# Feed-forward with block quantisation: a second slot in the quantiser of the inner activations, and the rounding of a tile moved behind the maximum of the next

## The diff under test

The quantiser of the inner gets two slots for quotient and scale. In the step of tile t VectorE now issues rounding and whole of tile t-1 after the maximum of t and before the exponent of t; the low part of the transposed inner (`ve_turn`) comes after the exponent. GpSimd restores tile t-1 behind the division of tile t and ahead of its work on the input pair. After the last pass VectorE and GpSimd do this for the last tile. Ahead of the passes the maximum of input pair 1 moves behind the second weight chunk and the first input's low part.

```diff
-    def __init__(self, nc, ctx, tag, width, over, at=None):
+    def __init__(self, nc, ctx, tag, width, over, at=None, slots=1):
...
-        self.n = n
-        self.top, self.scale, self.inverse = sb("top", [P, n]), sb("scale", [P, n]), sb("inverse", [P, n])
-        self.quot, self.power = sb("quot", [P, width]), sb("power", [P, width])
-        self.over = over if over is not None else sb("over", [P, width])[:]
+        self.n, self.slots = n, slots
+        self.top, self.inverse, self.scale = sb("top", n), sb("inverse", n), sb("scale", slots, n)
+        self.quot, self.power = sb("quot", slots, width), sb("power", width)
+        self.over = over if over is not None else sb("over", width)[:]
...
-    def ve_scales(self, ve, t, src):
+    def ve_scales(self, ve, t, src, slot=0):
         ve.tensor_reduce(self.top[:], self.blocks(src), X_AXIS, ALU.max, apply_absolute_value=True).then_inc(self.chain, 1)
         ve.wait_ge(self.chain, 2 * t + 1)
-        if not (isinstance(t, int) and t == 0):
-            ve.wait_ge(self.restored, t)
-        ve.tensor_scalar(self.scale[:], self.top[:], 1.0 / FP8_MAX, FP8_EPS, ALU.mult, ALU.max).then_inc(self.chain, 1)
+        if not (isinstance(t, int) and t < self.slots):
+            ve.wait_ge(self.restored, t - self.slots + 1)
+        ve.tensor_scalar(self.scale[:, slot], self.top[:], 1.0 / FP8_MAX, FP8_EPS, ALU.mult, ALU.max).then_inc(self.chain, 1)
         ve.wait_ge(self.chain, 2 * t + 2)
-        ve.reciprocal(self.inverse[:], self.scale[:]).then_inc(self.scaled, 1)
-
-    def pool_quotient(self, pool, t, src):
+        ve.reciprocal(self.inverse[:], self.scale[:, slot]).then_inc(self.scaled, 1)
+
+    def pool_quotient(self, pool, t, src, slot=0):
         pool.wait_ge(self.scaled, t + 1)
-        pool.tensor_tensor(self.blocks(self.quot[:]), self.blocks(src), self.spread(self.inverse[:]),
+        pool.tensor_tensor(self.blocks(self.quot[:, slot]), self.blocks(src), self.spread(self.inverse[:]),
                            ALU.mult).then_inc(self.quotients, 1)
 
-    def ve_power(self, ve, t):
+    def ve_power(self, ve, t, slot=0):
         ve.wait_ge(self.quotients, t + 1)
-        ve.tensor_single_scalar(self.power[:].bitcast(I32), self.quot[:].bitcast(I32), EXPONENT,
+        ve.tensor_single_scalar(self.power[:].bitcast(I32), self.quot[:, slot].bitcast(I32), EXPONENT,
                                 ALU.bitwise_and).then_inc(self.powers, 1)
...
-    def ve_round(self, ve, t):
+    def ve_round(self, ve, t, slot=0):
         ve.wait_ge(self.magics, t + 1)
-        ve.scalar_tensor_tensor(out=self.quot[:], in0=self.over, scalar=MAGIC_LEAST, in1=self.quot[:], op0=ALU.add,
+        ve.scalar_tensor_tensor(out=self.quot[:, slot], in0=self.over, scalar=MAGIC_LEAST, in1=self.quot[:, slot], op0=ALU.add,
                                 op1=ALU.add).then_inc(self.rounded, 1)
 
-    def ve_whole(self, ve, t):
+    def ve_whole(self, ve, t, slot=0):
         ve.wait_ge(self.rounded, t + 1)
-        ve.scalar_tensor_tensor(out=self.quot[:], in0=self.quot[:], scalar=MAGIC_LEAST, in1=self.over, op0=ALU.subtract,
-                                op1=ALU.subtract).then_inc(self.wholes, 1)
-
-    def pool_restore(self, pool, t, out):
+        ve.scalar_tensor_tensor(out=self.quot[:, slot], in0=self.quot[:, slot], scalar=MAGIC_LEAST, in1=self.over,
+                                op0=ALU.subtract, op1=ALU.subtract).then_inc(self.wholes, 1)
+
+    def pool_restore(self, pool, t, out, slot=0):
         pool.wait_ge(self.wholes, t + 1)
-        pool.tensor_tensor(self.blocks(out), self.blocks(self.quot[:]), self.spread(self.scale[:]),
+        pool.tensor_tensor(self.blocks(out), self.blocks(self.quot[:, slot]), self.spread(self.scale[:, slot]),
                            ALU.mult).then_inc(self.restored, 1)
...
-        qi = TileQuantizer(nc, ctx, "oi", FFN, over_ps[:])
+        qi = TileQuantizer(nc, ctx, "oi", FFN, over_ps[:], slots=2)
...
         def ve_scales_i(ve, t, at):
             ve.wait_ge(inner_done, 2 * t + 2)
-            qi.ve_scales(ve, t, inner[:, at])
+            qi.ve_scales(ve, t, inner[:, at], at % 2)
 
         def pool_quotient_i(pool, t, at):
-            qi.pool_quotient(pool, t, inner[:, at])
+            qi.pool_quotient(pool, t, inner[:, at], at % 2)
 
         def pool_restore_i(pool, t, at):
-            qi.pool_restore(pool, t, inner[:, at])
+            qi.pool_restore(pool, t, inner[:, at], at % 2)
+
+        def ve_rounding_i(ve, t, at):
+            qi.ve_round(ve, t, at % 2)
+            qi.ve_whole(ve, t, at % 2)
...
                     ve_weight(ve, 4 + par)
                 if par == 0 and inputs(1) is not None and not opened(it):
                     qx.ve_power(ve, inputs(1))
+                if tile(-1) is not None:
+                    ve_rounding_i(ve, tile(-1), place(-1))
+                qi.ve_power(ve, tile(0), place(0) % 2)
                 if tile(-2) is not None:
                     ve_turn(ve, tile(-2))
-                qi.ve_power(ve, tile(0))
                 if isinstance(it, int) and it == 1 and par == 1:
                     ve_late_statistics(ve)
                 if par == 0 and inputs(1) is not None and not opened(it):
@@ -2634,19 +2643,18 @@
                     qx.ve_whole(ve, inputs(1))
                 if par == 1 and inputs(2) is not None:
                     fx.ve_scales(ve, inputs(2), odd)
-                qi.ve_round(ve, tile(0))
-                qi.ve_whole(ve, tile(0))
 
         def pool_pass(pool, it, odd):
             for par, tile, inputs, place in each(it, odd):
                 pool_quotient_i(pool, tile(0), place(0))
+                if tile(-1) is not None:
+                    pool_restore_i(pool, tile(-1), place(-1))
                 if par == 0 and inputs(1) is not None and not opened(it):
                     fx.pool_restore(pool, inputs(1), 1 - odd)
                 if par == 1 and inputs(2) is not None:
                     fx.pool_quotient(pool, inputs(2), odd)
                 if tile(-3) is not None:
                     pool_add(pool, tile(-3), 1 - par)
-                pool_restore_i(pool, tile(0), place(0))
 
         def passes(engine, one_pass):
 
@@ -2662,15 +2670,16 @@
             @block.vector
             def _(ve):
                 ve_weight(ve, 0)
-                fx.ve_scales(ve, 1, 1)
                 ve_weight(ve, 1)
                 ve_input(ve, 0, 0)
+                fx.ve_scales(ve, 1, 1)
                 qx.ve_power(ve, 1)
                 ve_weight(ve, 2)
                 ve_weight(ve, 3)
                 qx.ve_round(ve, 1)
                 qx.ve_whole(ve, 1)
                 passes(ve, ve_pass)
+                ve_rounding_i(ve, BATCHES - 1, (BATCHES - 1) % 4)
                 ve_turn(ve, BATCHES - 2)
                 ve_turn(ve, BATCHES - 1)
 
@@ -2679,6 +2688,7 @@
                 fx.pool_quotient(pool, 1, 1)
                 fx.pool_restore(pool, 1, 1)
                 passes(pool, pool_pass)
+                pool_restore_i(pool, BATCHES - 1, (BATCHES - 1) % 4)
                 pool_add(pool, BATCHES - 3, 1)
```

More of the change, by code:

```diff
@@ L1 @@
+import math
 from contextlib import ExitStack
@@ L2242, with sb @@
 class TileQuantizer:
-    def __init__(self, nc, ctx, tag, width, over, at=None):
+    def __init__(self, nc, ctx, tag, width, over, at=None, slots=1):
         places = [at]
-        def sb(name, shape, dt=F32):
+        def sb(name, *shape):
             if at is None:
-                return ctx.enter_context(nc.sbuf_tensor(f"{tag}_{name}", shape, dt))
-            places.append(places[-1] + 4 * shape[1])
-            return nc.alloc_sbuf_tensor_at(f"{tag}_{name}", shape, dt, offset=places[-2])
+                return ctx.enter_context(nc.sbuf_tensor(f"{tag}_{name}", [P, *shape], F32))
+            places.append(places[-1] + 4 * math.prod(shape))
+            return nc.alloc_sbuf_tensor_at(f"{tag}_{name}", [P, *shape], F32, offset=places[-2])
         n = width // BLOCK
-        self.n = n
-        self.top, self.scale, self.inverse = sb("top", [P, n]), sb("scale", [P, n]), sb("inverse", [P, n])
-        self.quot, self.power = sb("quot", [P, width]), sb("power", [P, width])
-        self.over = over if over is not None else sb("over", [P, width])[:]
+        self.n, self.slots = n, slots
+        self.top, self.inverse, self.scale = sb("top", n), sb("inverse", n), sb("scale", slots, n)
+        self.quot, self.power = sb("quot", slots, width), sb("power", width)
+        self.over = over if over is not None else sb("over", width)[:]
         self.scaled, self.quotients, self.powers, self.magics, self.rounded, self.wholes, self.restored, self.chain = (
```

## What the kernel has to compute

```python
def _mx_dequant(t):
    rows, feat = t.shape
    blocks = t.reshape(rows, feat // 32, 32)
    max_abs = jnp.max(jnp.abs(blocks), axis=-1)
    scales = jnp.maximum(max_abs / 448.0, 1e-30)
    q = (blocks / scales[..., None]).astype(jnp.float8_e4m3fn).astype(jnp.float32)
    return (q * scales[..., None]).reshape(rows, feat)

def _mx_linear(x2d, w):
    return _mx_dequant(x2d) @ _mx_dequant(w).T

x2d = _layernorm(x, axis=-1).reshape(16 * 128, 256)
gate = _mx_linear(x2d, gate_w)          # 1024 x 256
up = _mx_linear(x2d, up_w)              # 1024 x 256
h = jax.nn.silu(gate) * up              # the "inner": 2048 x 1024
out = x + _mx_linear(h, down_w).reshape(16, 128, 256)
```

## Where the time went without the edit

| what | us |
|---|---|
| median of 3 runs | 1534.79 (1527.14 to 1535.23) |
| the profiled execution's own time | 1532.62 |
| span of its profile | 1530.8 |
| TensorE busy in the span | 1431.7 (94%) |
| VectorE | 855.0 (56%) |
| ScalarE | 713.9 (47%) |
| GpSimd | 647.4 (42%) |

### Profiler output for the unedited kernel

One profiled execution on the slowest core, in us unless ns is written; L12 is line 12 of the kernel. 1 busy time (PEld: TensorE's weight loads), 2 busy tenths in 40 slices (PEclk: granted clock), 3 DMA queues, 4 the chain that ended last, 5 costly groups with the idle time before them and its releaser, 6 DMA issues. The chain is left out here.

```text
span 1530.8 us, 25800 instructions
## 1 busy us (share of the span) xinstructions
PE 1431.7 (94%) x9260; PEld 1268.1 (83%) x9260; DVE 855.0 (56%) x1674; ACT 713.9 (47%) x1984; POOL 647.4 (42%) x522
## 2 busy tenths in 40 slices
PE   4799999999999987999999999998899999878997
PEld 4689999989999976888888888884788888767886
DVE  5733434334345775544433333458667777778885
ACT  4565544445444454322222222235677777644443
POOL 0043421331244540465373737331566666434553
PEclk9899999999999999999999999999799999999999
DMA  6201010000000001423231323500111111000000
GB/s 227 107 1 42 42 56 1 1 29 29 1 1 1 1 1 68 92 63 114 63 113 63 106 73 112 179 23 19 42 34 34 33 33 36 15 1 8 14 14 21
DMA packets 37017, 73.20 MB, mean 48 GB/s; under 512 B 6996, under 2 KB 13460, under 8 KB 35384
## 3 DMA queue, kind: packets, MB, share of 16 engines
q1 hardware_dynamic: 35256, 69.16, 14.7%
q10 hardware_dynamic: 1664, 2.76, 0.5%
HBM read 61.27 MB, written 2.24 MB: 41 GB/s over the span
## 5 line engine op out<-in xcount | busy, mean ns | idle before, releaser
L1256 POOL TENSOR_TENSOR in_lo<-inner,in_hi 128x512 fp32r<-128x512 f32 x100 | 129.2, 1292 | 238.0 <-ACT in_hi L1195 237.9
L1190 ACT ACTIVATE m_bank<-m_bank 128x512 f32<-128x512 f32 x100 | 58.1, 582 | 293.1 <-PE m_bank L951 293.0
L1229 DVE TENSOR_TENSOR gated<-m_bank,spread_cw 128x512 f32<-128x512 f32 x100 | 69.1, 691 | 213.1 <-ACT m_bank L1190 209.6
L721 POOL TENSOR_TENSOR b_prob<-b_prob,b_rec 128x512 f32<-128x512 f32 x64 | 66.6, 1041 | 255.6 <-DVE b_rec L684 255.6
L949 PE MATMUL m_bank<-m_hT_hi,m_hi 128*128 128x512 f32 x400 | 159.3, 398 | 0.8 <-DVE gated L1229 0.8
L950 PE MATMUL m_bank<-m_hT_lo,m_hi 128*128 128x512 f32 x400 | 158.8, 397 | 0.0
L951 PE MATMUL m_bank<-m_hT_hi,m_lo 128*128 128x512 f32 x400 | 158.6, 397 | 0.0
L619 ACT ACTIVATE b_prob<-b_prob,b_nmax 128x128 f32<-128x128 f32 x256 | 99.2, 389 | 79.5 <-DVE b_nmax L678 79.5
L949 PE MATMUL m_bank<-m_hi,in_hi 128*128 128x256 f32 x400 | 112.2, 281 | 0.0
L949 PE MATMUL b_ring<-hT_hi,w_hi 128*128 128x512 f32 x256 | 107.5, 420 | 4.9 <-DVE ao_lo L651 2.6
L950 PE MATMUL m_bank<-m_lo,in_hi 128*128 128x256 f32 x400 | 111.6, 279 | 0.0
(11 more groups left out here) (308 smaller groups left out, 4312.9 us busy)
## 6 DMA issues: line engine op xcount, KB each, us to landing
spread_cw<-cw_rows SPq DMA_DIRECT2D x104, 128.0 KB, 2.9
w_raw<-in_w_attn SPq DMA_DIRECT2D x8, 1024.0 KB, 5.5
t_swapped<-t_straight SPq DMA_DIRECT2D x128, 64.0 KB, 2.0
m_raw<-in_w_moe SPq DMA_DIRECT2D x20, 384.0 KB, 3.8
spread_cw<-cw_rows SPq DMA_DIRECT2D x16, 224.0 KB, 3.1
fw_raw<-in_w_ffn SPq DMA_DIRECT2D x1, 3072.0 KB, 9.8
spread_cw<-cw_rows SPq DMA_DIRECT2D x16, 192.0 KB, 2.8
spread_cw<-cw_rows SPq DMA_DIRECT2D x16, 160.0 KB, 2.7
```

What stands on the lines that cost most here:

```text
L721: pool.tensor_tensor(prob[:, h], prob[:, h], over_groups(rec[:, j % 2, h]), ALU.mult).then_inc(norm_done, 1)
L1190: act.activation(g_ps[i % 2][:], g_ps[i % 2][:], ACT.Silu).then_inc(silu_done, 1)
L1229: ve.tensor_tensor(gated[:, par], g_ps[par][:], spread_cw[:, j], ALU.mult).then_inc(gated_done, 1)
L1256: pool.tensor_tensor(in_lo[:, i % RING], inner[:, i % 2], in_hi[:, i % RING].bitcast(F32), ALU.subtract).then_inc(in_lod, 1)
```

## A guess before measuring

TensorE was taken as nearly the bound in the stage's middle. Opening -3, middle +2, last two tiles -1.4 and end +0.5 gave near -2 us: likeliest 1532.5 us, 8 in 10 between 1526 and 1537.

## Timing with the edit

The edit hardly moved the run time (+0.37%).

| | before | after |
|---|---|---|
| median of 20 runs each, us | 1531.08 (1526.81 to 1536.44) | 1536.34 (1532.29 to 1542.19) |
| ratio after / before, 95% interval | | 1.0037 [1.0025, 1.0049] |
| profiled execution's own time, us | 1532.62 | 1534.37 |
| span of its profile, us | 1530.8 | 1532.6 |
| TensorE busy, us | 1431.7 | 1429.6 |

A forecast was written before the change was run, and what follows sets the result against it.

The forecast's parts named there:

- within 0.5%: Whole kernel: time changes by no more than 0.5% either way, chance 0.81; faster by more 0.12, slower by more 0.07.
- TensorE is nearly the bound in the middle, and allows at most 0.4 us a tile: Middle: TensorE busy 19.52 of 20 us, about 9.5 us a tile alone against 9.9 now; at most 0.4 to gain.
- The pair's rounding becomes the last work ahead of the next inner, and TensorE stands for it: Middle: input pair's rounding, formerly ending 2.3 us before the next inner, comes last; GpSimd's 1.06 us restore follows before TensorE's transpose.
- TensorE stands about 1 us a pair, which loses 2 us over five pairs: Middle: TensorE stands about 1 us a pair instead of 0.5; a pair takes about 20.2 us instead of 19.8.
- The opening gains 5 us for tiles 1 to 3 and gives back 2 at the statistics; 3 us stay: Opening: VectorE no longer waits for ScalarE or the division, about 5 us; statistics behind one more rounding return about 2.
- The last two tiles win 0.7 us each, the end loses 0.5 us: End of the stage: a gain of 0.7 us for each of the last two tiles, a loss of 0.5 us.
- The sum: Whole kernel: -3 (opening) + 2 (middle) - 1.4 (last two tiles) + 0.5 (end), near -2 us.
- The strongest way to the other side: Input pair's chain also delays VectorE's next low part and division, 1 us a tile; opening gains only 2; about 1541 us.

## Review

### Why the prediction was wrong

**The main cause, outright.** The kernel became 5.3 us slower because TensorE, the bound of the middle, got a longer wait in every pair of tiles: 1.6 us instead of at most 0.5 before it may transpose the next input. A pair takes 20.7 us instead of 19.8, and the ten tiles between the transposes of inputs 5 and 15 take 103.6 us instead of 98.4. Two things must be done before that transpose, the input pair's restore on GpSimd and VectorE's reading of the PSUM bank that the input shares with the inner. The new order puts both late in VectorE's step, and GpSimd's restore of the previous tile, now in the same step, stretches the pair's rounding on VectorE. With the pair's rounding moved ahead and that restore moved behind, the ten tiles took 95.1 us and the kernel was 0.37% faster than before the change (ratio 0.9963 [0.9949, 0.9977]). With only the first it stayed 0.37% slower, with only the second 0.35%.

**The number and the sign.** The measured 1536.34 us lies inside the stated range of 1526 to 1537, and the change of 0.37% inside "within 0.5%", but the range is no credit to the working: it was set around a kernel before at 1534.79 us, the median of three runs, and 20 runs of it give 1531.08. Like against like, 2.3 us less was forecast and 5.3 us more was measured.

**"TensorE is nearly the bound in the middle, and allows at most 0.4 us a tile."** Right. With both moves a pair takes 19.0 us with TensorE busy all of it, against 19.8 before: 0.4 us a tile, which the change itself could not reach.

**"The pair's rounding becomes the last work ahead of the next inner, and TensorE stands for it."** Right in kind, and the reason for the loss. In the kernel before, with nothing done but this rounding put last, behind that of the inner, the time rose by 2.09% [1.90, 2.28]: being last is enough for a loss, though that place is later than the one in the change and the size does not carry over.

**"TensorE stands about 1 us a pair, which loses 2 us over five pairs."** This is the largest step that failed: it has no term for two operations that slow each other. It fits the rounding at 0.68 us, its duration in the old order, where GpSimd was idle beside it. In the new order it starts at 1443.08 us inside GpSimd's restore (1441.44 to 1443.74) and takes 1.21 us. With that restore moved away it took 0.68 us again, TensorE's wait fell from 1.6 to 1.1 us, and a pair from 20.7 to 20.2 us, the very pair time of the forecast. So in this order the collision is 2.7 of the middle's 5.2 us, and the other 2.5 belong to the order on VectorE. The two do not simply add: with the pair's rounding already moved ahead, moving the restore took 8.0 us off the middle (103.1 to 95.1). The Trainium skill, in "SBUF — State Buffer", section "Who interferes with whom", says that a VectorE instruction with two SBUF inputs contends with a GpSimd instruction that reads SBUF, and that the one issued later is blocked until the other ends. The traces agree: 1.21 us for 0.68 here, and 2.29 us for 0.69 where the operation started 1.7 us before the end of GpSimd's restore. The inner's own rounding, which reads one operand from PSUM, keeps its 1.21 us beside GpSimd's division.

**"The opening gains 5 us for tiles 1 to 3 and gives back 2 at the statistics; 3 us stay."** Sign right, size wrong: 0.9 us ahead at input 5. Counted from the same point ahead of the stage, VectorE began the inner of tile 3 3.3 us sooner (at 40.6 us, before 43.9) and the statistics 0.9 us sooner (49.0, before 49.9). So 3.3 us were gained where 5 were counted, and 2.4 given back where 2 were: the rounding and whole of tile 2, 1.16 and 1.22 us, now stand ahead of the statistics. One part of the missing gain was left out of the forecast: the maximum of input pair 1, moved behind the first input's low part, makes VectorE stand 1.16 us for GpSimd ahead of two weight chunks, and TensorE 2.22 us for them, so tile 0 is 1.3 us later. Undoing this alone brought tiles 1 to 3 forward by 1.3 us, of which 0.6 us was left at input 5. In the one profile of that kernel the rest went into TensorE's clock: in the 6 us behind a wait of 3.5 us in the step of tile 2 the granted clock was 0.50 of full speed, where the changed kernel had 0.72 behind a wait as long.

**"The last two tiles win 0.7 us each, the end loses 0.5 us."** The second holds (+0.6 us), the first fails. It fits VectorE's starts, 10.2 us apart there. TensorE's transposes of inputs 14 and 15 were 9.5 us apart already in the kernel before, and are after: VectorE was late there without holding TensorE, and there was nothing to win.

**The sum** was near -2 us and came out at +5.0 in the traces. The opening was short by 2.1 us. All that follows it was to cost 2 - 1.4 + 0.5 = 1.1 us and cost 5.8 (5.2 in the middle, 0.6 at the end): short by 4.7, of which 2.7 us are the collision and 1.4 the two tiles that won nothing; most of the other 0.6 is that the first of the five pairs took 19.3 us in the kernel before, not 19.8. Without the collision the terms still add up to a loss of about 2 us (-0.9 + 2.5 + 0.6), so the forecast of a gain needed the two credits that did not come as well.

**The strongest way to the other side** gave 6 us to the input pair's chain holding back VectorE's next low part, 1 us a tile instead of 0.2, with an opening that gains only 2. The loss was 5.3 us, and the number is near in part by luck: VectorE does stand 1.04 us for the input's high part, but once a pair, and it stands there because TensorE transposed the input late. With both moves that wait is gone.

**What stays open.** With both moves the stage is 3.4 us shorter than before in the traces, and the timed gain is 3.5 to 7.8 us; one profile of each does not settle whether the true gain is larger than the traces show. The 2.5 us of the middle that are not the collision were not split further between the pair's late place and the late low part: undoing the place alone only handed the wait from the one to the other.

### What to carry to other kernels

When work is moved out of a loop, list what must reach the bounding engine next and what now stands last before each of these: taking away one releaser of a wait may only hand it to the next, so a single undo that changes nothing does not clear the suspect. Look at what the moved instruction will run beside, too; a duration from the old order holds only if its neighbours stay. And read a possible gain from the starts of the bounding engine, not from those of the engine that feeds it.

### What the runs showed of the hardware

VectorE and GpSimd operations on SBUF slowed each other in both directions, and the added time is counted as busy. GpSimd's restore of 128x1024 took 1.91 or 1.92 us in all 16 tiles of the kernel before. After the change it took 2.29 or 2.30 us in 15 of 16, each time with VectorE's exponent (0.69 us, one SBUF operand) started 0.16 or 0.17 us before it. VectorE's 128x512 rounding took 1.21 us instead of 0.68, and in the kernel with the pair's rounding early its "whole" took 2.29 us instead of 0.69, when a restore was already running; in both cases it ended 0.55 us behind the restore's end. The 16 restores together rose from 30.7 to 36.4 us, which covers the 5.0 us by which GpSimd's busy time rose with no work added.
